# Expert results of a token side by side, one load for a segment from SyncE's queue, down products four tiles behind

## What was changed

The row of a token's result in `y_hbm` becomes 2 x token for its first expert and 2 x token + 1 for the other (before: token, and token + 2,048). So the two results of a token lie side by side, and a segment is one load of 512 KB, 4 KB for each partition. All four loads are issued from SyncE's queue in the order of the segments. VectorE and GpSimd keep their segments, and read `y_in` with a step of two rows. The down product follows its up product at a distance of four tiles.

```diff
-TURN_LAG, DOWN_LAG = 3, 5
+TURN_LAG, DOWN_LAG = 3, 4
...
-        y_in = [at(f"y_in{i}", (4160, 5184, 20288, 21312)[i], 2, TPS, P) for i in range(NS)]
+        y_in = [at(f"y_in{i}", (4160, 5184, 20288, 21312)[i], TPS, 2, P) for i in range(NS)]
...
-            for k in range(2):
-                there = y_hbm[k * T:(k + 1) * T].rearrange("(p t) c -> p t c", t=NT)
-                eng.dma_start(y_in[s][:, k], there[:, TPS * s:TPS * s + TPS]).then_inc(y_in_sem[s][k], 16)
+            there = y_hbm.rearrange("(p t k) c -> p t k c", t=NT, k=2)
+            eng.dma_start(y_in[s], there[:, TPS * s:TPS * s + TPS]).then_inc(y_in_sem[s], 16)
...
             results_stored(sp)
-            load_y(sp, 0)
-            load_y(sp, 2)
+            for s in range(NS):
+                load_y(sp, s)
...
-            pool.wait_ge(y_in_sem[1][0], 16)
-            pool.tensor_tensor(xs, xs, y_in[1][:, 0], ALU.add).then_inc(first_added, 1)
+            pool.wait_ge(y_in_sem[1], 16)
+            pool.tensor_tensor(xs, xs, y_in[1][:, :, 0], ALU.add).then_inc(first_added, 1)
             pool.wait_ge(first_added, 1)
-            pool.wait_ge(y_in_sem[1][1], 16)
-            pool.tensor_tensor(xs, xs, y_in[1][:, 1], ALU.add).then_inc(y_added_pool, 1)
+            pool.tensor_tensor(xs, xs, y_in[1][:, :, 1], ALU.add).then_inc(y_added_pool, 1)
...
             turned_weights(1)
-            results_stored(act)
-            load_y(act, 1)
-            load_y(act, 3)
...
-                token_done = mark(dve.scalar_tensor_tensor(out=y_row_f[:, n], in0=is_first[:, n], scalar=-float(T), in1=rows[:, n, P],
+                token_done = mark(dve.scalar_tensor_tensor(out=y_row_f[:, n], in0=is_first[:, n], scalar=-1.0, in1=rows[:, n, P],
...
-                dve.wait_ge(y_in_sem[s][0], 16)
-                settle(dve.tensor_tensor(xs, xs, y_in[s][:, 0], ALU.add))
-                dve.wait_ge(y_in_sem[s][1], 16)
-                dve.tensor_tensor(xs, xs, y_in[s][:, 1], ALU.add).then_inc(y_added, 1)
+                dve.wait_ge(y_in_sem[s], 16)
+                settle(dve.tensor_tensor(xs, xs, y_in[s][:, :, 0], ALU.add))
+                dve.tensor_tensor(xs, xs, y_in[s][:, :, 1], ALU.add).then_inc(y_added, 1)
...
-        "token": (NT * i[:, None] + np.arange(NT)[None] + T).astype(f),
+        "token": (2 * (NT * i[:, None] + np.arange(NT)[None]) + 1).astype(f),
```

More of the change, by code:

```diff
@@ L434, in build @@
         y_sent = [sem(f"y_sent{i}") for i in range(RING_Y)]
-        y_in_sem = [[sem(f"y_in{i}_{k}") for k in range(2)] for i in range(NS)]
+        y_in_sem = [sem(f"y_in{i}") for i in range(NS)]
         fin_act = sem("finished_by_act")
```

## The program it belongs to

```python
def _L3_ffn_ref(x, Wg, bg, W1, b1, W2, b2):
    E, K = 8, 2
    logits = jnp.einsum('bsd,de->bse', x, Wg) + bg
    topk_vals, topk_idx = jax.lax.top_k(logits, K)
    topk_w = jax.nn.softmax(topk_vals, axis=-1)
    one_hot = jax.nn.one_hot(topk_idx, E, dtype=x.dtype)
    weights_per_expert = jnp.einsum('bske,bsk->bse', one_hot, topk_w)
    h = jnp.einsum('bsd,edf->bsef', x, W1) + b1
    a, g = jnp.split(h, 2, axis=-1)
    act = jax.nn.silu(a) * g
    expert_out = jnp.einsum('bsef,efd->bsed', act, W2) + b2
    return jnp.einsum('bse,bsed->bsd', weights_per_expert, expert_out)
...
t = t + _L3_ffn_ref(_ln_t(t), ...)
x = _from_tokens(t, x)
```

## Where the time went without the edit

| | before |
|---|---|
| median of 3 runs | 530.58 us (530.35 to 532.19) |
| the profiled execution's own time | 531.98 us |
| its span | 530.2 us |
| TensorE matmul busy | 475.2 us (90%) |
| VectorE / ScalarE / GpSimd busy | 320.1 / 215.6 / 227.9 us |
| second stretch and its tail, 452 to 507 us | TensorE busy 51.90 of 55 us |
| 507 to 514 us | GpSimd busy 4.55 of 7 us |
| 514 to 524 us | DMA engines busy 0.66, 211 GB/s |

### Profiler output for the unedited kernel

One profiled execution on the slowest core, in us unless ns is written; L12 is line 12 of the kernel. 1 busy time (PEld: TensorE's weight loads), 2 busy tenths in 40 slices (PEclk: granted clock), 3 DMA queues, 4 the chain that ended last, 5 costly groups with the idle time before them and its releaser, 6 DMA issues.

```text
span 530.2 us, 9545 instructions
## 1 busy us (share of the span) xinstructions
PE 475.2 (90%) x3210; PEld 418.8 (79%) x3210; DVE 320.1 (60%) x821; ACT 215.6 (41%) x549; POOL 227.9 (43%) x193
## 2 busy tenths in 40 slices
PE   3999999999999999998898799899997886899953
PEld 2699999995899999985687567699797865678832
DVE  5955672475546762486655588735547557388733
ACT  1670000653450002465466265743632223367622
POOL 2605772910007770742326135704237167437652
PEclk9999999999999999998998699999999887999995
DMA  8997004000000002312000000000041212322116
GB/s 303 318 316 261 3 1 150 1 1 1 0 1 2 1 1 93 108 41 88 1 1 1 1 2 0 1 1 2 1 175 55 60 42 64 91 73 73 43 47 208
DMA packets 19183, 34.89 MB, mean 66 GB/s; under 512 B 5251, under 2 KB 14597, under 8 KB 18497
## 3 DMA queue, kind: packets, MB, share of 16 engines
q1 hardware_dynamic: 14528, 28.05, 16.7%
q0 software_dynamic: 2336, 4.46, 2.5%
q10 hardware_dynamic: 2272, 1.77, 1.0%
HBM read 28.97 MB, written 16.45 MB: 86 GB/s over the span
## 4 chain that ended last, share of the span: by engine, by line
PE 76%; DVE 9%; ACT 5%; issue 3%; DMA 3%; POOL 2%; DVEq 1%; SPq 0%; ACTq 0%; POOLq 0%
PE bank L798 20%; PE bank L761 4%; PE bank L897 4%; PE bank L899 3%; PE bank L898 3%; PE bank L767 3%; PE bank L861 3%; PE bank L1102 3%; PE bank L835 3%; PE bank L745 3%; PE bank L1254 3%; PE bank L1117 2%; PE bank L811 2%; PE bank L786 2%; ACT part L1502 2%
## 5 line engine op out<-in xcount | busy, mean ns | idle before, releaser
L574 POOL TENSOR_TENSOR ring<-band,pw 128x640 f32<-128x640 f32 x54 | 85.1, 1601 | 109.2 <-PE bank L798 89.7
L798 PE MATMUL bank<-ring,G 128*128 128x128 f32 x960 | 107.5, 275 | 0.0
L798 PEld LDWEIGHTS bank<-ring,G 128*128 128x128 f32 x960 | 107.4, 192 | 0.0
L574 DVE TENSOR_TENSOR ring<-band,pw 128x640 f32<-128x640 f32 x42 | 58.5, 1426 | 12.5 <-PE bank L798 12.5
L703 POOL DMA_INDIRECT y_hbm<-ys,y_row x39 | 38.8, 994 | 27.2 <-ACT ys L1613 14.8
L687 POOL DMA_INDIRECT rows_hbm<-xn_tm,slot x32 | 31.3, 979 | 40.9 <-DVE slot L2119 31.7
L1298 ACT ACTIVATE A<-bank 128x512 f32<-128x512 f32 x12 | 7.2, 597 | 92.0 <-PE bank L798 92.0
L2259 DVE TENSOR_TENSOR hb<-bank,b 128x512 f32<-128x512 f32 x39 | 26.9, 690 | 13.8 <-PE bank L899 10.5
L1597 ACT ACTIVATE sil<-hb 128x256 f32<-128x256 f32 x39 | 16.3, 418 | 32.9 <-DVE hb L2259 32.7
L1657 DVE COPY A<-bank 128x512 f32<-128x512 f32 x12 | 8.3, 691 | 34.8 <-PE bank L798 34.8
L654 POOL TENSOR_TENSOR xl<-xnT,xh 128x512 fp32r<-128x512 f32 x8 | 10.7, 1338 | 34.2 <-ACT xh L1298 34.2
(11 more groups left out here) (302 smaller groups left out, 1115.7 us busy)
## 6 DMA issues: line engine op xcount, KB each, us to landing
rows_hbm<-in_pad SPq DMA_DIRECT2D x16, 651.8 KB, 16.3
rows<-rows_hbm SPq DMA_DIRECT2D x39, 66.0 KB, 1.9
W1r<-in_W SPq DMA_DIRECT2D x8, 256.0 KB, 2.9
b<-in_b SPq DMA_DIRECT2D x1, 2048.0 KB, 8.1
band<-in_band SPq DMA_DIRECT2D x4, 480.0 KB, 8.0
band<-in_band SPq DMA_DIRECT2D x1, 1920.0 KB, 9.9
W<-in_W SPq DMA_DIRECT2D x1, 1024.0 KB, 4.7
y_in<-y_hbm SPq DMA_DIRECT2D x4, 256.0 KB, 6.7
```

The source lines that it names most:

```text
L574: return eng.tensor_tensor(ring[:, (layer * NG + g) % RING].rearrange("p k (c w) -> p k c w", c=GC), band[:, g].unsqueeze(2).to_broadcast( ...
L798: ins = pe.matmul(p[:, i * P:(i + 1) * P], G[:, g, kh * B:kh * B + P], ring[:, (layer * NG + g) % RING, kh], start=(kh == 0), stop=(kh == ...
```

## A guess before measuring

TensorE was taken to bound the tiles, but not the end, where scatters, loads and additions follow. Gains of 1.28 + 0.4 + 1.3 + 0.6 = 3.6 us from 530.6 gave 527.0 us, range 525.0 to 529.8.

## On the chip

Run time went up by 2.7%.

| | before | changed |
|---|---|---|
| median of 4 runs | 531.38 us | 544.49 us |
| ratio to before, 95% interval | | 1.0272 (1.0185 to 1.0359) |
| span of the profiled execution | 530.2 us | 542.2 us |
| start of the filling matmuls ahead of the second stretch | 452.91 | 456.89 |
| first up product of the second stretch | 457.52 | 461.51 |

The kernel became 2.7% slower. Up to 426 us the two traces run level to within 0.2 us. By differences of the table, the first stretch gives +3.98 us, the 30 tiles of the second +10.81 (55.11 us against 44.30 from first to last up product), the way from the last up product to the last scatter -1.29, and the way from the first load to the end -1.52 (14.73 against 16.25). With 0.02 from the two rows between, that is +12.00, the difference of the spans. So the ends of the work became 2.81 us shorter, and the tiles took over five times as much.

The account below looks back on a forecast made before the run.

Parts of the forecast that it names:

- the step that failed: In the tiles: the copy of the turned activation ends over half a microsecond before TensorE needs it, so no new stall.
- the second wrong step: End of first stretch: one down product moves into TensorE's waiting time; second stretch starts about 0.5 us earlier, 0.4 counted.
- One scatter fewer behind the last tiles: After the last tiles: four scatters instead of five remain after the one at 505.37, so loads start 1.28 us earlier.
- The longer rows in a single queue: Final loads of results: with packets twice as long, first issue to last landing takes 8.4 us instead of 9.7, 1.3 less.
- The 0.6 us for additions behind the last landing: At the end: segments land in order, leaving VectorE two additions of 0.69 us instead of three, 0.6 us less.
- The route to no gain that was named: One queue takes about 10.6 us, 0.9 more, and TensorE waits 0.1 us in each of 30 tiles: about 532 us.

## Review

### Why the prediction was wrong

It forecast 527.0 us, 3.6 less than before; the change took 13 us more.

The main cause of the loss: with down products at four tiles, each needs a copy of the turned activation that ScalarE makes late, because in ScalarE's order it stands behind the SiLU of a newer tile. So the step that failed is the one that said that this copy ends over half a microsecond before TensorE would need it and that a distance of four tiles brings no new stall. With the down products at four tiles as the only change the kernel took 545.3 us against 531.6; with everything but that it took 530.1. With the copy moved ahead of SiLU in ScalarE's order, four tiles and the new loads took 532.0. That is still not 527: in the profiled execution of that kernel, 6 us of the second stretch ran at a granted clock of 0.72 with 21 matmuls, where 32 ran at 1.00 with the distance back at five, and why the clock fell there stays open.

The timeline of the kernel before shows which copy a down product would need at four tiles:

```profile
485.94 0.38 PE L1245 MATMUL bank<-ident,act 128*128 128x128 f32 x2
...
487.14 0.42 ACT L1597 ACTIVATE sil<-hb 128x256 f32<-128x256 f32 x1 [0.58 <-DVE hb L2259]
487.30 0.38 PE L1245 MATMUL bank<-ident,act 128*128 128x128 f32 x2
...
487.46 0.36 ACT L1298 ACTIVATE actT<-bank 128x256 f32<-128x256 f32 x1
487.51 0.61 PE L1254 MATMUL bank<-W,actT 128*128 x4
```

The copy at 487.46 is of the turning at 485.94, since the turning at 487.30 had not ended. It starts 1.5 us behind the start of its turning, because in the kernel's order ScalarE first does the SiLU of a newer tile (487.14), which waits for that tile's up product and for VectorE's bias. At a distance of five, this copy is for the down product one tile on. At four it is for the one at 487.51, and it ends at 487.82. From 478 to 491 us six of nine tiles would thus be 0.14 to 0.31 us short, and a hand-over of 0.24 (seen below) on top; the other three, where TensorE first turns rows of new tiles, would have 0.28 us or more to spare.

In the changed kernel this closes a loop through three engines, shown for one tile by the timeline:

```profile
490.18 0.39 PE L897 MATMUL bank<-W1h,gh 128*128 x1
...
490.72 0.69 DVE L2254 TENSOR_TENSOR hb<-bank,b 128x512 f32<-128x512 f32 x1 [1.14 <-PE bank L897]
...
491.44 0.42 ACT L1595 ACTIVATE sil<-hb 128x256 f32<-128x256 f32 x1 [1.22 <-DVE hb L2254]
...
491.77 0.37 ACT L1296 ACTIVATE actT<-bank 128x256 f32<-128x256 f32 x1
...
492.37 0.52 PEld L1252 LDWEIGHTS bank<-W,actT 128*128 128x128 f32 x4 [0.21 <-issue]
492.38 0.71 PE L1252 MATMUL bank<-W,actT 128*128 x4
```

Up product, bias, SiLU, copy, down product: the copy ends at 492.14 and the down product that needs it starts 0.24 us later, 1.81 us behind the up product's last matmul as the chain has it (490.57). TensorE has only a turning, a down product, the next up product and another turning to do in between, in an unbroken row about 0.22 + 0.45 + 0.7 + 0.22 = 1.6 us by the chain. So TensorE waits for ScalarE, ScalarE for VectorE and VectorE for TensorE. One round covers two tiles: from the up product at 487.43 to the one at 491.22 it is 3.79 us, where two tiles of the kernel before take 2.72 (485.16 to 487.88). Over the whole second stretch a tile takes 1.90 us instead of 1.53 (55.11 and 44.30 us over 29 tiles).

Where VectorE is late, it is worse. At the end of the first stretch VectorE first works out the addresses of the other tiles, ScalarE's SiLU waits 6.75 us for the bias, and the copy stands behind it:

```profile
448.08 0.42 ACT L1595 ACTIVATE sil<-hb 128x256 f32<-128x256 f32 x1 [6.75 <-DVE hb L2254]
...
448.40 0.37 ACT L1296 ACTIVATE actT<-bank 128x256 f32<-128x256 f32 x1
...
449.01 1.22 PE L1252 MATMUL bank<-W,actT 128*128 x4 [5.58 <-ACT actT L1296]
```

Thus the second wrong step: a start of the second stretch 0.4 us earlier. It came 3.98 us later, in two parts of about equal size. The first wait for a copy, 1.09 us at 436.77, came right behind one of 1.16 us for a gated activation; after it the granted clock was 0.55 from 437 to 440 us, where it had been 1.00, with 12 matmuls instead of 21, and VectorE began with the addresses 2.03 us later. Then, at 449.01, an up product of the first stretch still stood behind the down product that waited, where TensorE had before made it ahead of the wait; it took 1.46 us at a granted clock of 0.50.

Of the other steps two held and one did not. One scatter fewer behind the last tiles was forecast at 1.28 us and brought 1.29. (The last scatter whose idle time the timeline puts down to ScalarE is the one at 506.65 and not the one at 505.37, but that idle time is the usual 0.30 us, so the sum stands.) The longer rows in a single queue were forecast to bring the last landing 1.3 us nearer; it was at least 1.8 (7.9 us at most instead of 9.7), and what the rows and what the queue gave was not separated. The 0.6 us for additions behind the last landing did not come, since the end now hangs on GpSimd's additions of the second segment, which TensorE turns back ahead of the third and fourth, and VectorE's additions end later too: one of them took 1.63 us instead of 0.69. Loads and additions together gave 1.52 us of the 1.9 forecast. The route to no gain that was named, TensorE waiting 0.1 us in each tile, was the right kind of loss with a price far too low: 0.37 us in each of 29.

### What to carry to other kernels

Before a distance in a software pipeline is cut, follow the one tile that will be needed through every engine's queue, and count what stands ahead of it there: the slack of a copy is set by its place in the queue, not by its duration. An operation that only waits for the main engine does not belong behind one that waits for a longer chain. And a wait that breaks a row of matmuls costs more than its idle time shows: compare the busy time of equal matmuls too.

### What the runs showed of the hardware

Additions of the same size can slow each other when VectorE and GpSimd do them at once. The timeline of the kernel with only the new loads:

```profile
520.14 0.69 DVE L2266 TENSOR_TENSOR X_tm<-X_tm,y_in 128x512 f32<-128x512 f32 x1 [1.05 <-DMA y_in<-y_hbm]
520.29 1.66 POOL L723 TENSOR_TENSOR X_tm<-X_tm,y_in 128x512 f32<-128x512 f32 x1
520.87 1.64 DVE L2267 TENSOR_TENSOR X_tm<-X_tm,y_in 128x512 f32<-128x512 f32 x1
```

VectorE's addition is 0.69 us otherwise and GpSimd's 1.28. VectorE's first one here, which began 0.15 us before GpSimd's, took its usual time; its second one ends 0.56 us behind GpSimd's, as if it had stood until then. The Trainium skill, "SBUF — State Buffer", section "Who interferes with whom", says that a VectorE instruction with two inputs in SBUF contends with a GpSimd instruction that reads SBUF. The trace agrees for the second addition, 1.64 us against 0.69. In the changed kernel the same pair took 1.80 us on GpSimd and 1.63 on VectorE, and both lie ahead of its end.
